# Reordering the attention steps of a vision tower: totals, out products, scores and mask

**Trace summary.** One profiled execution on the slowest core, in us unless ns is written; L12 is line 12 of the kernel. 1 busy time (PEld: TensorE's weight loads), 2 busy tenths in 40 slices (PEclk: granted clock), 3 DMA queues, 4 the chain that ended last, 5 costly groups with the idle time before them and its releaser, 6 DMA issues.

```text
span 399.0 us, 8351 instructions
## 1 busy us (share of the span) xinstructions
PE 310.1 (78%) x3026; PEld 240.7 (60%) x3035; DVE 307.3 (77%) x760; ACT 242.2 (61%) x430; POOL 134.4 (34%) x223
## 2 busy tenths in 40 slices
PE   0799979575845949899898989987777998666863
PEld 0699979454634728587685858855554665333432
DVE  2268997776976697778888887788868689999981
ACT  2165557647272673757658675764764677778762
POOL 0232332130335222202222040221234657887772
PEclk9999999977895866899899998989698999999998
DMA  8957800012220518426174562726061232335344
GB/s 300 364 145 265 290 2 0 2 51 85 60 75 9 124 65 182 133 89 184 62 163 147 148 173 68 184 73 177 21 174 64 75 56 66 81 79 118 82 119 119
DMA packets 69321, 46.60 MB, mean 117 GB/s; under 512 B 43680, under 2 KB 68512, under 8 KB 68768
## 3 DMA queue, kind: packets, MB, share of 16 engines
q1 hardware_dynamic: 68992, 45.97, 40.8%
q10 hardware_dynamic: 288, 0.10, 0.2%
HBM read 13.55 MB, written 2.36 MB: 40 GB/s over the span
## 4 chain that ended last, share of the span: by engine, by line
PE 36%; DVE 21%; ACT 8%; issue 7%; POOL 4%; DMA 3%; ACTq 0%; POOLq 0%; SPq 0%
PE ps L788 11%; PE ps L871 10%; PE ps L813 5%; POOL a L1509 3%; DVE hmax L1333 3%; DVE qt_memory L1330 3%; PE ps L925 3%; PE ps L835 2%; DVE y L1314 2%; DVE total L1281 2%; DVE qp L1231 2%; DMA qp<-qp 2%; PE ps L855 2%; ACT qp L1063 2%; ACT e L1141 2%
## 5 line engine op out<-in xcount | busy, mean ns | idle before, releaser
L871 PE MATMUL ps<-z_memory,ow_hi 128*128 128x288 f16 x288 | 61.6, 302 | 0.1
L1503 POOL TENSOR_TENSOR e<-s,top 128x64 f32<-128x64 f32 (+4 forms) x40 | 18.5, 496 | 112.4 <-DVE top L1274 112.4
L1063 ACT ACTIVATE qp<-ps,qbias 128x288 f16<-128x288 f32 x72 | 35.3, 500 | 31.3 <-PE ps L788 31.1
L1231 DVE SCALAR_TENSOR_TENSOR qp<-ps,qbias,qp 128x288 f16<-128x288 f32 x72 | 35.6, 514 | 19.9 <-ACT qp L1063 19.7
L788 PE MATMUL ps<-xnT_hi,wq_hi 128*128 128x288 f16 x144 | 43.8, 304 | 2.6 <-PEq L124 2.6
L1314 DVE TENSOR_TENSOR y<-ps,y 72x512 f16<-72x512 f32 x56 | 36.5, 682 | 10.1 <-ACT y L1082 10.0
L788 PE MATMUL ps<-xnT_lo,wq_hi 128*128 128x288 f16 x144 | 43.5, 302 | 0.0
L871 PE MATMUL ps<-z_memory,ow_lo 128*128 128x288 f16 x144 | 43.3, 301 | 0.0
L788 PE MATMUL ps<-xnT_hi,wq_lo 128*128 128x288 f16 x144 | 43.3, 300 | 0.0
L855 PE MATMUL ps<-aT,v 108*72 108x512 f16 x64 | 27.7, 453 | 19.7 <-DVE y L1314 14.2
L1476 POOL TENSOR_TENSOR xnT_lo<-xnT_hi 128x1024 f32<-128x1024 f32 x18 | 34.1, 1894 | 22.2 <-ACT xnT_hi L1099 21.7
(11 more groups left out here) (175 smaller groups left out, 840.0 us busy)
## 6 DMA issues: line engine op xcount, KB each, us to landing
qT_memory<-qp SPq DMA_DIRECT2D x72, 144.0 KB
z_memory<-y SPq DMA_DIRECT2D x63, 144.0 KB
xr<-in_x_dram SPq DMA_DIRECT2D x2, 2304.0 KB, 11.4
xr<-in_x_dram SPq DMA_DIRECT2D x2, 1152.0 KB, 8.3
out_dram<-h SPq DMA_DIRECT2D x18, 128.0 KB, 2.0
z_memory<-qT_memory SPq DMA_DIRECT2D x9, 144.0 KB
wd<-in_L_attn_Wd_w_dram SPq DMA_DIRECT2D x2, 576.0 KB
z_memory<-in_L_attn_out_w_dram SPq DMA_DIRECT2D x9, 128.0 KB
```

Source lines behind the costliest of these rows:

```text
L871: mm = pe.matmul(ps[:, out_bank(g, m), 0:GT], w[:, c, m * P:(m + 1) * P], z[:, g % 2, c, part, :], start=(n == 0), stop=(n == 3 * LC - 1))
L1063: nc.scalar.activation(qp[:, c, 0, :].rearrange("p (r w) -> p r w", w=GRID), by_row(ps[:, Q_BANKS[c % 3], 0:GT]), ACT.Identity, bias=qbias ...
L1231: dve.scalar_tensor_tensor(out=qp[:, c, 1, :].rearrange("p (r w) -> p r w", w=GRID), in0=by_row(ps[:, Q_BANKS[c % 3], 0:GT]), scalar=qbias ...
```

**Timings so far.**

| | us |
|---|---|
| median of 3 runs | 401.57 (401.29 to 402.23) |
| profiled execution, its own time | 400.8 |
| its span | 399.0 |
| TensorE busy | 310.1 (78%) |
| VectorE busy | 307.3 (77%) |
| ScalarE busy | 242.2 (61%) |
| GpSimd busy | 134.4 (34%) |
| mean granted TensorE clock | 0.915 |
| steps 2 to 5 begin on TensorE at | 152.13, 178.51, 202.63, 225.24 |
| step 6 begins at | 249.52 |

**Computes.**

```python
h = patches(x) @ W                                   # (64, 36, 256)
xn = layernorm(h)
Wdkv = xn @ latent_w + latent_b                      # keys and values, 72 wide
q = einsum('btc,hcl->bhtl', xn, Wd_w) + Wd_b
scores = einsum('bhtl,bsl->bhts', q, Wdkv) / sqrt(16)
attn = softmax(where(causal, scores, -inf))
y = einsum('bhts,bsl->bhtl', attn, Wdkv)
h = h + y.transpose(0, 2, 1, 3).reshape(b, t, 16 * 72) @ out_w + out_b
h = h + bitlinear(relu(bitlinear(ln(h), w_gate)) ** 2 * bitlinear(ln(h), w_up), w_down)
```

**Modification.** Four things move. ScalarE's exponential goes from behind query chunk 6 to behind chunk 4, and VectorE's totals from behind chunk 8 to behind chunk 6. The second half's out products are spread 3, 4, 5, 4, 3, 3, 3, 2 over the values instead of 0, 2, 2, 2, 3, 4, 6, 8, and their waits move from the second value to the first. The scores are computed segments 2 and 3 first (PSUM bank 2), then 0, 1 and the rest (bank 3), with a semaphore count after each bank; the queries are tiled and the mask is added in the same order, the mask of a bank as soon as its scores are there. In VectorE's stream the maximum over the scores (`take_top`) now comes directly behind the mask, then query chunk 0, then the copy of the turned shares.

```diff
-            EXP_BEHIND, TOTALS_BEHIND = 6, 8
+            EXP_BEHIND, TOTALS_BEHIND = 4, 6
+            SEG_ORDER = (2, 3, 0, 1, NJ)
-            OUT_PARTS = (0, 2, 2, 2, 3, 4, 6, 8)
+            OUT_PARTS = (3, 4, 5, 4, 3, 3, 3, 2)
...
                 def score(g, k):
-                    n, i, part = k // (3 * G), k // 3 % G, k % 3
+                    place_in_order, i, part = k // (3 * G), k // 3 % G, k % 3
+                    n = SEG_ORDER[place_in_order]
...
-                        pe.wait_ge(*((q_segments, NJ * g + n + 1) if n < NJ else (q_tiled, g + 1)))
+                        pe.wait_ge(*((q_segments, NJ * g + place_in_order + 1) if n < NJ else (q_tiled, g + 1)))
...
-                    if k == SCORES - 1:
+                    if k == 2 * 3 * G - 1 or k == SCORES - 1:
                         mm.then_inc(scores, 1)
...
                 def out_second(g, i):
-                    if i == 1:
+                    if i == 0:
                         if early(g, 1):
                             pe.wait_ge(ow_split, 3)
                         else:
...
                 def tile_q(g):
                     dve.wait_ge(q_moved, 16 * LC * (g + 1))
                     if not early(g, 1):
-                        dve.wait_ge(scores, g)
+                        dve.wait_ge(scores, 2 * g)
...
-                    for j in range(NJ):
+                    for j in SEG_ORDER[:NJ]:
...
                 def add_mask(g):
-                    dve.wait_ge(scores, g + 1)
                     if not early(g, 1):
                         dve.wait_ge(less_top, g)
-                    for n in range(NJ):
+                    for n in SEG_ORDER[:NJ]:
+                        if n in (2, 0):
+                            dve.wait_ge(scores, 2 * g + (1 if n == 2 else 2))
...
                     add_mask(g)
+                    take_top(g)
+                    q(0)
                     if has_values:
                         aT_keep(g - 1, 1)
-                    q(0)
-                    take_top(g)
```

**Effect.** Run time went down by 3.8%.

| | before | after |
|---|---|---|
| median of 4 runs, us | 401.9 (401.29 to 403.51) | 387.57 (383.25 to 388.29) |
| profiled execution, its own time, us | 400.8 | 387.9 |
| its span, us | 399.0 | 386.1 |
| mean granted TensorE clock | 0.915 | 0.905 |

The ratio after to before, taken from the means of the runs, is 0.9616, 95% interval 0.9585 to 0.9646: 3.8% or 15.4 us less. (The medians differ by 14.3 us, as one of the four runs after took 383.25 us, and the two profiles by 12.9 us.) The forecast was 9.6 us less.

A forecast was written before the change was run, and what follows sets the result against it. TensorE was taken to bound the time where the change acts. Five steps at 1.2 us (6 us), 3 us of clock loss and 0.5 us from steps 0 and 1 made about 9.5 us off 401.57: 392 us, range 386.5 to 398.5.

The forecast's parts named there:

- The gap in the steady step: TensorE's 1.81 us stand after the third value product: eight more out products fill 1.0 us, first y 0.4 us earlier.
- A new wait behind the query chunk: At TensorE, out products stand behind the eighth query chunk, itself behind the totals: about 0.7 us of new wait.
- The earlier totals do not shorten VectorE's work: On VectorE in a steady attention step, earlier totals only fill its small waits; no size of their own given.
- Steps 0 and 1 may give 0.5 us through earlier totals: In the first two steps, moving the totals forward was to save 0.5 us.
- Half of the clock losses given back, 3 us: TensorE's clock behind the gap: two thirds of five steps lose 1.7 us each; half of that returns, 3 us.
- The strongest way to a slower time: Delayed query chunks hold PSUM banks and q transfers: 1 us more in each of seven steps, 404 us; slower 0.11.
- The order of scores, mask and maximum: On VectorE, the first bank's mask can use the 0.95 us in which VectorE waited for all scores.

**Why the prediction was right about the gap and wrong about the size.**

The changed kernel takes 0.9616 of the time before (0.9585 to 0.9646), 15.4 us less; 9.6 us were forecast. **The main causes are two, in different steps.** In steps 2 to 6 TensorE's gap ahead of the fourth value product is filled: 8.6 us less in the profiles (121.5 to 112.9 us), 6.6 of them the gap itself. In steps 0 and 1, 6.4 us less (55.9 to 49.5 us), 4.8 of them in step 0, chiefly because GpSimd's five products there (the exponentials by rtotal, the reciprocal of the totals) are done ahead of VectorE's query tiling and no longer held up by it: 3.60 us instead of 8.14. The stretches before and behind gained nothing: the rest is 125.4 and 125.5 us, and the embedding, which the change does not touch, was 1.9 us longer in the profile after (98.2 against 96.2 us, at a granted clock of 0.93 against 0.96).

*The gap in the steady step: right.* The prediction took 1.2 us off each of five steps: eight more out products, 1.0 us, in the gap of 1.81 us, and the first y 0.4 us earlier. (The four out products that were ahead of the gap before stand two behind the second value product and two behind the third, not four behind the third as the prediction has it; the count of eight more holds.) At full granted clock a step fell by 1.31 us (22.61 to 21.30), which is 6.6 us in five steps against the 6 forecast. The first y came 0.6 us earlier (10.7 us behind the start of the step instead of 11.35). With the out products spread alone, a full-clock step fell to 21.47 us and the kernel by 9.1 us (ratio 0.9774).

*A new wait behind the query chunk: right in kind, somewhat smaller.* 0.7 us was expected at TensorE, because the out products now stand behind query chunk 7, which stands behind the totals; 0.44 us was measured there, and 0.17 us more for a query chunk's bank.

*"The earlier totals do not shorten VectorE's work": right for the steady step.* With the exponential and the totals moved alone, the gap of 1.81 us broke into 0.55, 0.19 and 0.59 us and a full-clock step became only 0.15 us shorter.

*"Steps 0 and 1 may give 0.5 us through earlier totals": this is the step that failed.* They gave 6.4 us in the profiles, and the 5.9 us in between match the miss of 5.8 us. With the exponential and the totals moved in step 0 alone, and everything else as before, the kernel took 5.2 us less (ratio 0.9871, 0.9843 to 0.9899). The prediction put 0.5 us on these two steps without a row of them. In step 0 VectorE has other work: behind the totals it splits the out weights and tiles the queries, nearly all of it in SBUF, for about 6 us. Before, GpSimd's products started 0.2 us ahead of it, and one multiplication of 128x128 took 5.4 us; after, they start 1.0 us ahead, and it took 0.4 us. That it was the neighbour and not step 0 itself was shown by adding a wait to the kernel before: with VectorE idle for 1.85 us until GpSimd was done, the five products took 2.07 instead of 8.14 us and the kernel got 3.2 us faster (ratio 0.9921, 0.9894 to 0.9947). The trace of before had the sign in plain sight, in the chain that ended last, at step 0 and then as a later step has it:

```profile
116.60 8.15 POOL a L1509 x5
...
260.70 2.09 POOL a L1509 x5
```

The Trainium skill, page "GPSIMD Engine Reference", section "8. Key points", says that GpSimd shares its SBUF interfaces with VectorE and meets contention from VectorE instructions in a two-port mode or with two SBUF inputs. The trace agrees for the low half of the out weights, which has two SBUF inputs: products that took 294, 422 and 610 ns without it took 1333, 1137 and 1423 ns beside it. The tiling is a copy within SBUF; which mode it ran in the trace does not show, but in the kernel before no product ended in the 3.1 us beside it. During the query and key chunks, which VectorE reads from PSUM, the products of 128x128 and 128x192 took 401 and 507 ns, as with VectorE idle.

*Half of the clock losses given back, 3 us: right in direction, the size varies.* Steps 2 to 6 shrank by 8.6 us, 6.6 of them by the gap, which leaves 2 us for the clock. Steps at lower clock remain: 24.01 us at 0.89 and 22.69 us at 0.97 beside 21.30 us at 1.00. Against five steps of full-clock length, steps 2 to 6 lost 8.0 to 8.4 us in the three profiles with the old gap (before, the totals moved in step 0 alone, the added wait), and 3.8 to 6.4 us in the four with a smaller one; the changed kernel's own profile has the 6.4. (The profile with only the order changed kept the old gap too, but has no full-clock step to compare with.) So some of the loss comes back where the gap is smaller; by what mechanism, and how much in one step, is not shown. The mean clock of the whole run says little: the four runs of the changed kernel had 0.905 to 0.926, 21 runs of the kernel before 0.902 to 0.915. The Trainium skill, page "TensorE: Matmul & The Clock Gate", section "What's actually happening", says that one kernel can show a different number of slow matmuls at its start from run to run. The traces here show such a difference in the middle of a kernel too: step 4, with the same instructions in the same order, took 22.61 us in the kernel before and 24.28 us where only the exponential and the totals of step 0 had moved.

*The strongest way to a slower time, late query chunks that delay the transfers and cost 1 us in each step: seen once, small.* In one step after the change VectorE waited 1.38 us for the query transfer and TensorE 0.66 us for VectorE. It did not turn the result.

*The order of scores, mask and maximum: expected to help through 0.95 us at the mask.* Alone it did nothing (402.56 us, ratio 1.0004, 0.9982 to 1.0026). Whether it contributes beside the other two parts was not tried.

The parts do not add up: totals alone 13.4 us, out products alone 9.1 us, both with the new order 15.4 us. At full clock they do: a step became 0.15 us shorter with the totals alone, 1.14 with the out products alone and 1.31 with all. What does not add up is the rest of steps 2 to 6, the loss by the clock: of 8.4 us the totals alone took off 4.6, the out products alone 3.1, and all together 2.0. What stays open is why. The clock shows the same spread elsewhere: with the totals put back late in step 0, the changed kernel lost 5.5 us in steps 0 and 1 but only 2.1 us in the whole, and in its profile steps 2 to 6 were 2.1 us shorter than in the changed kernel's.

**What to carry to other kernels.**

Before moving a VectorE operation in a pipeline, look at the first and the last step by themselves: a group's mean (here 602 ns for GpSimd's products, 401 ns beside 5422 ns by shape) hides one instruction that was held up for 5 us by its neighbour. Where GpSimd work on the critical chain and long SBUF work on VectorE can meet, put VectorE's PSUM reads between them; even an idle wait on VectorE can pay (3.2 us here). And measure each part of a change alone, and compare steps at the same granted clock: at full clock the gains of the parts added up here, in the whole time they did not (13.4 and 9.1 us alone, 15.4 together).

**What the runs showed of the hardware.**

- A GpSimd multiplication of 128x128 f32 took 401 ns with VectorE idle and 5422 ns beside VectorE's out-weight split and query tiling. Beside the split only, the products took 1333 instead of 294 ns (128x64), 1423 instead of 610 (128x256) and 1137 instead of 422 (128x144). Beside the tiling it looks like a full stop: in the 3.1 us from 119.9 to 123.0 of the kernel before no product of GpSimd ended.
- VectorE's eight tiling copies took 2.76 us both with GpSimd waiting (before) and without it (after): they were not slowed. The split was, a little: its slowest piece took 1175 ns after, where GpSimd's last product ended beside it, and 1005 ns before.
- The granted clock of steps with equal instructions, as a mean over the step, took values from 0.85 to 1.00, which are stretches at 1.2 GHz among those at 2.4 GHz. Here 4.62 us at the start of step 5 after the change, behind the step with the late transfer, ran wholly at the lower level:

```profile
207.00:211.00 4.00, 4.00 (x35) 3.01 (x32) 2.62 (x6) 3.93 (x11) 0.00 (x0) 1.00 0.24 77
211.00:215.38 4.38, 3.64 (x110) 3.33 (x109) 4.38 (x16) 1.01 (x3) 0.00 (x0) 0.84 0.56 179
215.38:220.00 4.62, 4.62 (x31) 3.80 (x32) 3.67 (x13) 1.88 (x3) 1.93 (x5) 0.50 0.88 167
```

TensorE had been busy to 211 without a gap since 207, then stood 0.66 us, and the clock fell. That such a gap alone decides it is not shown: step 4 of the kernel before kept 1.00 over its whole length with a gap of 1.81 us in it.
